# Graph attention with residual and layer norm on eight cores: first-pass sums sorted into high and low halves and added by an accumulating transfer, the residual too, and comparisons one unit further ahead from unit 30

## The chip, the cores and the metric

The kernel runs on all 8 cores of one Trainium2 chip, each core on its own 1024 of the 8192 nodes, with no traffic between the cores. The metric is the device time of the slowest core in microseconds. A core has TensorE (PE), VectorE (DVE), ScalarE (ACT) and GpSimd (POOL); SP and POOL issue most of the transfers.

## The reference

Every node attends to its neighbours with 4 heads of 32 features each:

```python
h = (x @ W.T).reshape(n, 4, 32)
C = alpha_src[None] + alpha_dst[:, None]          # per pair of nodes and head
tau = adj.T[..., None] * exp(max(0.2 * C, C))
z = einsum('mnh,nhf->mhf', adj.T * tau / tau.sum(axis=1), h)
out = layernorm(x + z.reshape(n, 128) + bias)
```

The exponential of the larger of two terms is split: where C is above zero one factorisation into a source part and a target part holds, elsewhere another. So a core needs, for each target, the sum over its neighbours of one set of source vectors, and the sum over those neighbours with positive C of both sets.

## The kernel before

**Tiling.** The 8192 sources are 64 tiles of 128; two tiles are a unit. There are two passes, each over 32 units and two heads, so units 0 to 31 are the first pass and units 32 to 63 (`TOTAL` is 64) the second. The core's 1024 targets are 8 blocks, and each block has one of the 8 PSUM banks for its sums. A unit costs PE 48 matmuls (`products`): for 8 blocks and 2 tiles, one with the plain adjacency (L365) and two with the masks of the two heads (L369). In the first pass unit 31 runs block by block, and `close_block` follows each block; the second pass's `open_block` waits until ScalarE has copied that block's sums out (`sums_out`). The last three units of the second pass run block by block too.

**Masks.** The mask of a unit holds four pieces (tile and head). DVE makes one or two by comparing (`compare_unit`, L532), ACT makes the rest with a sign function (`signs`, L403), and DVE then ANDs all four with the adjacency (`pack_unit`, L543), which PE waits for. `vector_pairs` gives DVE two pieces in units 32 to 36, one in 37 to 45, and from 46 on two in even units and one in odd ones. There are 9 mask buffers. In the loop over k, DVE compares for unit `k + LEAD`, makes low parts and products where a new part is due, packs unit k, and then may do one step of the end of the first pass.

**Values.** The value vectors come in parts of 4 units. DVE multiplies (`product`, L659), ACT or a transfer casts to fp16, and DVE subtracts the cast from the product to get the low half (`low_parts`, L648), so a matmul has high and low halves side by side. From part 10 on the cast is a transfer issued by POOL (L877), and `low_parts` waits for its landing.

**End of the first pass.** ACT copies the 8 banks into `raw` (L456), each with 3 sets of 2 halves of 66 columns. DVE then spreads eight steps over units 36 to 43, one behind each pack (`end_first_pass`): add the low halves to the high ones, combine, weigh, add, invert, divide, add the residual, statistics. POOL adds the bias to the residual `x_res` by an accumulating transfer (L881) behind the cast of part 11. The rest of the work on the second pass is at the end of the kernel, by groups of blocks.

Of the kernel before, what the change touches and what calls it, by code (L numbers as in the profile page):

```python
# [9 lines left out]
ALU = mybir.AluOpType  # L10
# [4 lines left out]
P = 128  # L15
# [3 lines left out]
def gat_residual_layernorm(nc, xT, x_own, adj, weights, bias, out):  # L19
# [3 lines left out]
    PASSES = 2  # L23
    HP = HEADS // PASSES
# [57 lines left out]
    BIAS_BEHIND = 11  # L82
    SUMS_AT = 1
    FIRST_ENDS = 8
    ENDS_AT = 4
# [17 lines left out]
    with ctx:  # L103
# [23 lines left out]
        raw = hp[:, 0, 0:BLKS * SETS * 2 * PW].rearrange("p (b k c) -> p b k c", b=BLKS, k=SETS)  # L127
# [96 lines left out]
        res_biased = sem("res_biased")  # L224
        zeros_ready = sem("zeros_ready")
# [12 lines left out]
        def block_sums(b):  # L238
            return ps[:, b, 0:SETS * 2 * PW].rearrange("p (k c) -> p k c", k=SETS)

        def totals(own):
            return raw[:, own, HP, 0:RW].rearrange("p b (h v) -> p b h v", h=HP)

        def masked(own, k):
            return raw[:, own, 0:HP, k * VW:(k + 1) * VW]
# [148 lines left out]
        def _(act):  # L394
# [59 lines left out]
            def evacuate(b):  # L454
                act.wait_ge(sums_done, b + 1)
                nc.scalar.copy(raw[:, b, :, :], block_sums(b)).then_inc(sums_out, 1)  # L456
# [30 lines left out]

            act.wait_ge(first_end, FIRST_ENDS)
            for b0, nb in GROUPS:
                for b in range(b0, b0 + nb):  # L490
                    act.wait_ge(sums_done, BLKS + b + 1)
                    nc.scalar.copy(raw[:, b, :, PW:2 * PW], block_sums(b)[:, :, PW:2 * PW]).then_inc(low_out, 1)  # L492
# [4 lines left out]
        def _(dve):  # L497
# [178 lines left out]
            def end_first_pass(at):  # L676
                total = totals(everything)
                if at == 0:
                    dve.wait_ge(sums_out, BLKS)
                    last = nc.vector.tensor_tensor(raw[:, :, :, 0:PW], raw[:, :, :, 0:PW], raw[:, :, :, PW:2 * PW], ALU.add)  # L680
                elif at == 1:
                    dve.wait_ge(first_end, 1)
                    for h in range(HP):
                        last = nc.vector.scalar_tensor_tensor(total[:, :, h, :], total[:, :, h, :], FLAG, masked(everything, 0)[:, :, h, :],
                                                              ALU.mult, ALU.subtract)
                elif at == 2:
                    dve.wait_ge(weights_ready, 1)
                    dve.wait_ge(first_end, 2)
                    last = nc.vector.tensor_tensor(total, total, weights_of(everything, 0), ALU.mult)
                elif at == 3:  # L690
                    dve.wait_ge(first_end, 3)
                    last = nc.vector.tensor_tensor(total, total, masked(everything, 1), ALU.add)
                elif at == 4:
                    dve.wait_ge(first_end, 4)
                    last = nc.vector.reciprocal(rden[:, :, :], total[:, :, :, FO])
                elif at == 5:
                    dve.wait_ge(first_end, 5)
                    last = nc.vector.tensor_tensor(first, total[:, :, :, 0:FO], rden[:, :, :].unsqueeze(3).to_broadcast([P, BLKS, HP, FO]), ALU.mult)
# [20 lines left out]
            for k in range(max(2, len(PACKS_AT)), TOTAL):  # L719
                compare_unit(k + LEAD)  # L720
                if k == WEIGHTS_AT:
                    dve.wait_ge(dcol_copied, BLKS // CH)
                    nc.vector.tensor_tensor(w_m[:, :, :], d_col[:, :, :], mxa[:, 0:HEADS].unsqueeze(2).to_broadcast([P, HEADS, BLKS]),
                                            ALU.add).then_inc(weights_shifted, 1)
                if k + 1 in PART_UNIT[2:PARTS]:
                    n = PART_OF[k + 1]
                    low_parts(n)
                    if n + 1 < PARTS:
                        product(n + 1)
                pack_unit(k)  # L730
                if 0 <= k - UNITS - ENDS_AT < FIRST_ENDS:
                    end_first_pass(k - UNITS - ENDS_AT)
# [16 lines left out]
            def add_parts(e):  # L749
                own = own_of(e)  # L750
                dve.wait_ge(low_out, own.stop)
                sums = ps[:, own, 0:SETS * 2 * PW].rearrange("p b (k c) -> p b k c", k=SETS)
                step(e, nc.vector.tensor_tensor(raw[:, own, :, 0:PW], sums[:, :, :, 0:PW], raw[:, own, :, PW:2 * PW], ALU.add))  # L753

            def subtract_masked(e):
                own = own_of(e)
                after_step(e)
                for h in range(HP):
                    last = nc.vector.scalar_tensor_tensor(totals(own)[:, :, h, :], totals(own)[:, :, h, :], FLAG,
                                                          masked(own, 0)[:, :, h, :], ALU.mult, ALU.subtract)  # L760
# [12 lines left out]
            def invert(e):
                own = own_of(e)
                after_step(e)
                step(e, nc.vector.reciprocal(rden[:, own, :], totals(own)[:, :, :, FO]))

            def divide(e):
                own = own_of(e)
                after_step(e)  # L780
                step(e, nc.vector.tensor_tensor(y[:, own, LAST].rearrange("p b (h v) -> p b h v", h=HP), totals(own)[:, :, :, 0:FO],
                                                rden[:, own, :].unsqueeze(3).to_broadcast([P, own.stop - own.start, HP, FO]), ALU.mult))

            def residual(e):
                own = own_of(e)
                after_step(e)
# [48 lines left out]
        def _(pool):  # L835
# [37 lines left out]
            for n in range(CAST_FROM, PARTS):  # L873
# [4 lines left out]
                if n == BIAS_BEHIND:  # L878
# [3 lines left out]
                                   accum_op=ALU.add).then_inc(res_biased, 16)  # L882

# [39 lines left out]
```

## Time and profile before

| | us |
|---|---|
| median of 3 runs (lowest, highest) | 233.47 (233.41, 233.67) |
| time of the profiled execution | 233.22 |
| span of its slowest core, core 0 | 231.5 |
| spans of the eight cores | 229.7 to 231.5 |
| PE busy in the span | 211.0 (91%) |
| DVE busy | 210.7 (91%) |
| ACT busy | 195.5 (84%) |
| POOL busy | 29.0 (13%) |

The busy times are unions: matmuls overlap in their pipeline. The profiled execution's own time is 1.7 us over its span, and 0.25 us under the median of the runs.

### The profile page before, as it was taken

How to read it: one execution, taken by the hardware profiler on the slowest of the kernel's cores; microseconds unless marked ns; L12 is line 12 of the kernel's file. 1: busy time of each engine (PE TensorE's matmuls, PEld its weight loads, DVE VectorE, ACT ScalarE, POOL GpSimd, SP SyncE). 2: the span in 40 equal slices, each digit the busy share in tenths (PEclk: the TensorE clock that was granted, in tenths of full speed). 3: DMA queues.
4: the chain of work that ended last, by engine and by line, in shares of the span. 5: the costliest groups of instructions: out<-in, count | busy, mean ns of one | idle time of the engine just before them, and what ended most of it. 6: DMA issues, size and time to landing. Idle time of an engine off the chain costs nothing.

```text
span 231.4 us, 7366 instructions; the slowest of 8 cores (229.7 to 231.5 us)
## 1 busy us (share of the span) xinstructions
PE 211.0 (91%) x3301; PEld 202.7 (88%) x3301; DVE 210.7 (91%) x307; ACT 195.5 (84%) x220; POOL 29.0 (13%) x56
## 2 busy tenths in 40 slices
PE   6998899699999999999997999799899999999920
PEld 5687749599999999999997999799899999999920
DVE  1399889999999999898989999999999999997793
ACT  2279957799999999999995999999999999991340
POOL 2033919500000000000000031000000000000111
PEclk9999999999999999999999999999999999999985
DMA  6999999999999999999982018020202112000002
GB/s 146 285 298 108 81 89 84 74 80 86 85 86 87 86 90 84 87 85 90 85 123 54 17 36 108 0 50 8 43 3 50 20 33 45 4 3 3 0 25 68
DMA packets 9952, 16.72 MB, mean 72 GB/s; under 512 B 832, under 2 KB 4160, under 8 KB 9536
## 3 DMA queue, kind: packets, MB, share of 16 engines
q0 software_dynamic: 6656, 10.81, 51.0%
q1 hardware_dynamic: 3120, 5.31, 8.2%
q8 instruction: 26, 0.43, 0.8%
q10 hardware_dynamic: 144, 0.13, 0.2%
q14 instruction: 6, 0.05, 0.1%
HBM read 38.47 MB, written 0.52 MB: 169 GB/s over the span
## 4 chain that ended last, share of the span: by engine, by line
DVE 50%; PE 27%; issue 14%; ACT 4%; DMA 2%; another core or an unknown queue 1%; POOLq 0%; POOL 0%; DVEq 0%
DVE mask L543 17%; DVE mask L532 17%; PE ps L369 14%; PE ps L365 7%; DVE vals L648 4%; DVE fbuf L659 4%; PE ps L312 3%; PE ps L292 2%; ACT mask L403 2%; ACT hp L419 2%; DMA w_att<-in_weights 2%; DVE hp L680 1%; DVE hp L753 1%; DVE fbuf L625 0%
## 5 line engine op out<-in xcount | busy, mean ns | idle before, releaser
L369 PE MATMUL ps<-vals,mask 128*128 128x132 f16 x2048 | 180.1, 219 | 0.0
L403 ACT ACTIVATE mask<-d_bc,s_all 128x1024 fp8e4<-128x1024 f32 x158 | 166.6, 1156 | 0.0
L369 PEld LDWEIGHTS ps<-vals,mask 128*128 128x128 fp8e4 x2048 | 159.0, 96 | 0.0
L365 PE MATMUL ps<-vals,adj_low 128*128 128x132 f16 x512 | 90.0, 221 | 4.3 <-DVE mask L543 4.2
L365 PE MATMUL ps<-vals,x_all 128*128 128x132 f16 x512 | 89.7, 221 | 1.5 <-DVE mask L543 1.4
L532 DVE TENSOR_SCALAR mask<-d_bc,neg_s 128x1024 fp8e4<-128x1024 f32 x98 | 70.5, 748 | 0.7 <-ACT hp L419 0.7
L365 PEld LDWEIGHTS ps<-vals,adj_low 128*128 128x128 fp8e4 x512 | 49.2, 96 | 5.2 <-DVE mask L543 2.9
L365 PEld LDWEIGHTS ps<-vals,x_all 128*128 128x128 fp8e4 x512 | 49.2, 96 | 1.8 <-DVE mask L543 1.8
L543 DVE SCALAR_TENSOR_TENSOR mask<-mask,x_all 128x1024 int32<-128x1024 int32 x32 | 39.0, 1223 | 2.7 <-DMA x_all<-in_adj 2.7
L543 DVE SCALAR_TENSOR_TENSOR mask<-mask,adj_low 128x1024 int32<-128x1024 int32 x32 | 38.9, 1217 | 0.0
L877 POOL DMA_DIRECT2D vals<-fbuf x7 | 3.7, 534 | 145.6 <-DVE fbuf L659 145.6
L659 DVE TENSOR_TENSOR fbuf<-hp,e 128x1056 f32<-128x1056 f32 (+1 forms) x16 | 19.5, 1218 | 0.0
L648 DVE TENSOR_TENSOR vals<-fbuf,vals 128x1056 f16<-128x1056 f32 (+1 forms) x16 | 19.5, 1218 | 0.0
L312 PEld LDWEIGHTS ps<-w_rhs,x_all 128*128 128x128 f32 x128 | 15.3, 190 | 4.1 <-ACT hp L419 2.3
L312 PE MATMUL ps<-w_rhs,x_all 128*128 128x132 f32 (+1 forms) x128 | 16.6, 282 | 1.7 <-ACT hp L419 1.7
L854 POOL DMA_DIRECT2D adj_low<-in_adj x16 | 9.8, 635 | 17.0 <-DMA x_all<-in_xT 17.0
L445 ACT CAST vals<-fbuf 128x1056 f16<-128x1056 f32 (+1 forms) x9 | 9.1, 1012 | 2.8 <-DVE fbuf L659 1.5
L492 ACT COPY hp<-ps 128x198 f32<-128x198 f32 x8 | 2.6, 324 | 10.2 <-PE ps L349 10.2
L419 ACT COPY hp<-ps 128x528 f32<-128x528 f32 x16 | 9.4, 626 | 1.4 <-PE ps L312 1.4
L854 POOL DMA_DIRECT2D x_all<-in_adj x16 | 8.9, 590 | 3.6 <-PE ps L292 3.6
L563 DVE TENSOR_REDUCE x_top<-x_all 128x1 f32<-128x2048 f32 (+2 forms) x6 | 9.2, 1566 | 0.0
L292 PE MATMUL ps<-x_all,w_rhs 128*128 128x512 f32 x16 | 9.1, 688 | 0.0
(88 smaller groups left out, 72.8 us busy)
## 6 DMA issues: line engine op xcount, KB each, us to landing
adj_low<-in_adj POOLq DMA_DIRECT2D x16, 256.0 KB, 25.4
x_all<-in_adj POOLq DMA_DIRECT2D x16, 256.0 KB, 62.3
x_all<-in_xT SPq DMA_DIRECT2D x3, 1024.0 KB, 13.5
vals<-fbuf POOLq DMA_DIRECT2D x7, 264.0 KB, 2.9
x_all<-in_xT SPq DMA_DIRECT2D x2, 256.0 KB, 4.3
x_all<-in_xT SPq DMA_DIRECT2D x1, 512.0 KB, 7.6
x_res<-in_x_own SPq DMA_DIRECT2D x1, 512.0 KB, 6.5
x_res<-bias_bc POOLq DMA_DIRECT2D x1, 512.0 KB, 6.5
```

Source lines behind the costliest of these rows:

```text
L292: nc.tensor.matmul(ps[:, bank, :], w_rhs[:, ROW + h:ROW + h + 1].to_broadcast([P, P]), x_all[:, half * PIECE:(half + 1) * PIECE], start=Tr ...
L312: last = nc.tensor.matmul(ps[:, HBANKS[c % len(HBANKS)] + j // 2, j % 2 * HSTEP:j % 2 * HSTEP + cols], x_all[:, t * P:(t + 1) * P], w_rhs[ ...
L365: nc.tensor.matmul(ps[:, b, HP * 2 * PW:SETS * 2 * PW].rearrange("p (l h v) -> p l h v", l=2, h=HP), adj_unit(u)[:, j, m], v.rearrange("p ...
L369: last = nc.tensor.matmul(ps[:, b, h * 2 * PW:(h + 1) * 2 * PW].rearrange("p (l w) -> p l w", l=2), mask8[:, k % NMASK, h, j, m], v[:, :, ...
L403: return nc.scalar.activation(mask8[:, k % NMASK, h, j, :], d_bc[:, i * HP + h, :], ACT.Sign, bias=s_all[:, at:at + 1], saturate=False)
L419: nc.scalar.copy(hp[:, :, c * CH * RW:(c + 1) * CH * RW].rearrange("p s (t w) -> p t s w", t=CH), tiles[:, :, 0:ROW].rearrange("p t (s w) ...
L532: last = nc.vector.tensor_scalar(mask8[:, k % NMASK, h, j, :], d_bc[:, i * HP + h, :], neg_s[:, at:at + 1], 0.5, ALU.is_gt, ALU.subtract, ...
L543: nc.vector.scalar_tensor_tensor(flags, flags, SIGN_SHIFT, adj_words.unsqueeze(1).to_broadcast([P, HP, UT * OWN // 4]), ALU.logical_shift_ ...
L563: nc.vector.tensor_reduce(x_top[:, loads:loads + 1], x_all[:, starts[loads]:starts[loads + 1]], axis=AX.X, op=ALU.max, apply_absolute_valu ...
L648: nc.vector.tensor_tensor(vals[:, n % NV, 1, 0:tiles, :], factors(n, 0, tiles), vals[:, n % NV, 0, 0:tiles, :], ALU.subtract).then_inc(lo_ ...
L659: nc.vector.tensor_tensor(fbuf[:, n % NF, 0:shape[1], :, :], hq[:, q, :].unsqueeze(2).to_broadcast(shape), e12[:, q, :].unsqueeze(3).to_br ...
L854: pool.dma_start(adj_unit(u), adj[u]).then_inc(a_loaded[u], 16)
```

## The change

Four things change.

- `raw` is laid out with all high halves first and all low halves behind them. ACT's copies write both in one instruction as before, in the new order. The sum of the halves of the first pass is made by an accumulating transfer that POOL issues behind the cast of part 10 (`ADDS_BEHIND`), and no longer by DVE; it waits for all eight copies. The bias transfer comes right behind it, and so ahead of the cast of part 11.
- The residual of the first pass is added to `y` by another accumulating transfer, behind the cast of part 12, after the division.
- The six steps that stay on DVE stand behind the packs of units 37, 38, 39, 40, 41 and 45 (`FIRST_ENDS`). The first waits for `parts_added`, the last for `res_added`.
- From k = 30 on DVE compares three units ahead (`LEAD_GROWS`). ACT copies the sums out behind the signs of unit 34, one unit later than before (`SUMS_AT`).

```diff
     LEAD = 2
+    LEAD_GROWS = (30,)
-    BIAS_BEHIND = 11
-    SUMS_AT = 1
-    FIRST_ENDS = 8
-    ENDS_AT = 4
+    ADDS_BEHIND = 10
+    SUMS_AT = 2
+    FIRST_ENDS = [5, 6, 7, 8, 9, 13]
+    RES_ADD_BEHIND = 12
...
-        raw = hp[:, 0, 0:BLKS * SETS * 2 * PW].rearrange("p (b k c) -> p b k c", b=BLKS, k=SETS)
+        raw = hp[:, 0, 0:BLKS * SETS * 2 * PW].rearrange("p (b l c) -> p b l c", b=BLKS, l=2)
...
-                nc.scalar.copy(raw[:, b, :, :], block_sums(b)).then_inc(sums_out, 1)
+                nc.scalar.copy(parts(b), block_sums(b)).then_inc(sums_out, 1)
...
+            def compared_to(k):
+                return k + 1 + LEAD + sum(k >= grows for grows in LEAD_GROWS)
...
                 if at == 0:
-                    dve.wait_ge(sums_out, BLKS)
-                    last = nc.vector.tensor_tensor(raw[:, :, :, 0:PW], raw[:, :, :, 0:PW], raw[:, :, :, PW:2 * PW], ALU.add)
+                    dve.wait_ge(parts_added, 16)
+                    for h in range(HP):
+                        last = nc.vector.scalar_tensor_tensor(by_head(total)[:, :, h, :], by_head(total)[:, :, h, :], FLAG,
+                                                              masked(everything, 0)[:, :, h, :], ALU.mult, ALU.subtract)
...
-                elif at == 6:
-                    dve.wait_ge(res_biased, 16)
-                    dve.wait_ge(first_end, 6)
-                    last = nc.vector.tensor_tensor(y[:, :, 0:HP * FO], y[:, :, 0:HP * FO], x_res[:, :, 0:HP * FO], ALU.add)
                 else:
-                    dve.wait_ge(first_end, 7)
+                    dve.wait_ge(res_added, 16)
...
-                compare_unit(k + LEAD)
+                for n in range(compared_to(k - 1), compared_to(k)):
+                    compare_unit(n)
...
-                if n == BIAS_BEHIND:
+                if n == ADDS_BEHIND:
+                    pool.wait_ge(sums_out, BLKS)
+                    pool.dma_start(raw[:, :, 0, :], raw[:, :, 1, :], accum_op=ALU.add).then_inc(parts_added, 16)
                     pool.wait_ge(bias_loaded, 16)
                     pool.wait_ge(res_loaded, 16)
                     pool.dma_start(x_res[:, :, :], bias_bc[:, :].unsqueeze(1).to_broadcast([P, BLKS, FEAT]),
                                    accum_op=ALU.add).then_inc(res_biased, 16)
+                if n == RES_ADD_BEHIND:
+                    pool.wait_ge(first_end, 5)
+                    pool.wait_ge(res_biased, 16)
+                    pool.dma_start(y[:, :, 0:HP * FO], x_res[:, :, 0:HP * FO], accum_op=ALU.add).then_inc(res_added, 16)
```

The order of DVE's instructions at the pass boundary before, from the pack of unit 29 to that of unit 32 (L532 compares, L543 packs, L648 and L659 make low parts and a product):

```order
L543 SCALAR_TENSOR_TENSOR mask<-mask,x_all 128x1024
L532 TENSOR_SCALAR mask<-d_bc,neg_s 128x1024 x2
L543 SCALAR_TENSOR_TENSOR mask<-mask,x_all 128x1024
L532 TENSOR_SCALAR mask<-d_bc,neg_s 128x1024 x2
L648 TENSOR_TENSOR vals<-fbuf,vals 128x1056
L659 TENSOR_TENSOR fbuf<-hp,e 128x1056
L543 SCALAR_TENSOR_TENSOR mask<-mask,x_all 128x1024
L532 TENSOR_SCALAR mask<-d_bc,neg_s 128x1024 x2
L543 SCALAR_TENSOR_TENSOR mask<-mask,adj_low 128x1024
```

The same stretch of the changed kernel, where the lines are L545, L556, L661 and L672:

```order
L556 SCALAR_TENSOR_TENSOR mask<-mask,x_all 128x1024
L545 TENSOR_SCALAR mask<-d_bc,neg_s 128x1024 x4
L556 SCALAR_TENSOR_TENSOR mask<-mask,x_all 128x1024
L545 TENSOR_SCALAR mask<-d_bc,neg_s 128x1024 x2
L661 TENSOR_TENSOR vals<-fbuf,vals 128x1056
L672 TENSOR_TENSOR fbuf<-hp,e 128x1056
L556 SCALAR_TENSOR_TENSOR mask<-mask,x_all 128x1024
L545 TENSOR_SCALAR mask<-d_bc,neg_s 128x1024 x2
L556 SCALAR_TENSOR_TENSOR mask<-mask,adj_low 128x1024
```

Two comparisons have moved ahead of the pack of unit 30; every later pack has one unit's comparisons more in front of it.

POOL's queue before, from the last loads of the adjacency on:

```order
L854 DMA x_all<-in_adj 128x2048 x16
L877 DMA vals<-fbuf 128x1056 x2
L881 DMA x_res<-bias_bc 128x8x128
L877 DMA vals<-fbuf 128x1056 x5
L887 TENSOR_TENSOR rstd<-rstd,halfpow 128x2
```

POOL's queue of the changed kernel, where L889 is the cast, L892 the sum of the halves, L895 the bias and L900 the residual:

```order
L866 DMA x_all<-in_adj 128x2048 x16
L889 DMA vals<-fbuf 128x1056
L892 DMA hp<-hp 128x8x198
L895 DMA x_res<-bias_bc 128x8x128
L889 DMA vals<-fbuf 128x1056 x2
L900 DMA y<-x_res 128x8x64
L889 DMA vals<-fbuf 128x1056 x4
L905 TENSOR_TENSOR rstd<-rstd,halfpow 128x2
```

Two accumulating transfers now stand between the casts of parts 10 and 11, and a third between those of parts 12 and 13.

## Rows read from the trace of the kernel before

**Rows 1.** Spans and granted TensorE clock, two of the eight cores.

```profile
core 0: 231.5 us, clock 0.984
core 1: 229.7 us, clock 0.989
```

**Rows 2.** Timeline of PE, core 0: start, length, [idle before]; units 30, 31, 39, 43, 44.

```profile
121.87 0.22 PE L365 MATMUL ps<-vals,x_all 128*128 128x132 f16 x1
...
126.29 0.23 PE L365 MATMUL ps<-vals,x_all 128*128 128x132 f16 x1 [1.47 <-DVE mask L543]
...
150.36 0.23 PE L365 MATMUL ps<-vals,adj_low 128*128 128x132 f16 x1 [1.20 <-DVE mask L543]
...
161.80 0.23 PE L365 MATMUL ps<-vals,adj_low 128*128 128x132 f16 x1
...
165.36 0.22 PE L365 MATMUL ps<-vals,adj_low 128*128 128x132 f16 x1 [0.60 <-DVE mask L543]
```

**Rows 3.** Stretches of PE, L369 alone (32 of these matmuls are a unit).

```profile
168.15:209.95 41.80, 41.80 (x482) 37.26 (x480) 1.00 0.11 22
...
126.29:150.36 24.07, 22.80 (x256) 19.85 (x256) 1.00 0.31 47
```

**Rows 4.** Timeline of DVE, core 0, from the pack of unit 29 to that of 31.

```profile
117.65 1.23 DVE L543 SCALAR_TENSOR_TENSOR mask<-mask,x_all 128x1024 int32<-128x1024 int32 x1 [1.08 <-DMA x_all<-in_adj]
118.79 1.41 DVE L532 TENSOR_SCALAR mask<-d_bc,neg_s 128x1024 fp8e4<-128x1024 f32 x2
120.21 1.23 DVE L543 SCALAR_TENSOR_TENSOR mask<-mask,x_all 128x1024 int32<-128x1024 int32 x1
121.35 1.41 DVE L532 TENSOR_SCALAR mask<-d_bc,neg_s 128x1024 fp8e4<-128x1024 f32 x2
122.67 1.25 DVE L648 TENSOR_TENSOR vals<-fbuf,vals 128x1056 f16<-128x1056 f32 x1
...
125.01 1.22 DVE L543 SCALAR_TENSOR_TENSOR mask<-mask,x_all 128x1024 int32<-128x1024 int32 x1
```

**Rows 5.** Timeline of DVE, core 0, second pass: steps that leave or move.

```profile
139.46 1.81 DVE L680 TENSOR_TENSOR hp<-hp 128x1584 f32<-128x1584 f32 x1
141.18 0.75 DVE L532 TENSOR_SCALAR mask<-d_bc,neg_s 128x1024 fp8e4<-128x1024 f32 x1
...
146.75 1.25 DVE L648 TENSOR_TENSOR vals<-fbuf,vals 128x1056 f16<-128x1056 f32 x1
...
156.93 0.68 DVE L702 TENSOR_TENSOR y<-y,x_res 128x512 f32<-128x512 f32 x1
157.53 0.74 DVE L532 TENSOR_SCALAR mask<-d_bc,neg_s 128x1024 fp8e4<-128x1024 f32 x1
...
161.66 1.10 DVE L706 BATCH_NORM_STATS2 stats<-y 128x6 f32<-128x64 f32 x8
162.69 1.40 DVE L532 TENSOR_SCALAR mask<-d_bc,neg_s 128x1024 fp8e4<-128x1024 f32 x2
...
172.39 1.22 DVE L543 SCALAR_TENSOR_TENSOR mask<-mask,adj_low 128x1024 int32<-128x1024 int32 x1
```

**Rows 6.** Timeline of ACT, core 0, at the copies out of PSUM.

```profile
126.86 3.24 ACT L456 COPY hp<-ps 128x396 f32<-128x396 f32 x8 [2.85 <-PE ps L349]
129.91 45.89 ACT L403 ACTIVATE mask<-d_bc,s_all 128x1024 fp8e4<-128x1024 f32 x44
```

**Rows 7.** Timeline of POOL, core 0: the cast of part 11 and the bias.

```profile
136.91 0.53 POOL L877 DMA_DIRECT2D vals<-fbuf  x1 [10.99 <-DVE fbuf L659]
137.44 2.07 POOL L881 DMA_DIRECT2D x_res<-bias_bc  x1
```

**Rows 8.** Transfers: median time from issue to landing.

```profile
vals<-fbuf POOLq DMA_DIRECT2D x7, 264.0 KB, 2.9
...
x_res<-bias_bc POOLq DMA_DIRECT2D x1, 512.0 KB, 6.4
```

**Rows 9.** The stretch in which the bias transfer moves; the last two columns are DMA share and GB/s.

```profile
140.10:143.60 3.50, 3.50 (x65) 3.50 (x62) 3.50 (x5) 3.50 (x5) 0.00 (x0) 1.00 1.25 157
```

**Rows 10.** Timeline of DVE, core 1: the pack of unit 30.

```profile
118.44 1.23 DVE L543 SCALAR_TENSOR_TENSOR mask<-mask,x_all 128x1024 int32<-128x1024 int32 x1 [0.66 <-DMA x_all<-in_adj]
```

More of the change, by code:

```diff
@@ L224, in gat_residual_layernorm @@
         res_biased = sem("res_biased")
+        parts_added = sem("parts_added")
+        res_added = sem("res_added")
         zeros_ready = sem("zeros_ready")
@@ L238, in block_sums, with parts, by_head @@
         def block_sums(b):
-            return ps[:, b, 0:SETS * 2 * PW].rearrange("p (k c) -> p k c", k=SETS)
+            return ps[:, b, 0:SETS * 2 * PW].rearrange("p (k l c) -> p l k c", k=SETS, l=2)
+        def parts(b):
+            return raw[:, b, :, :].rearrange("p l (k c) -> p l k c", k=SETS)
         def totals(own):
-            return raw[:, own, HP, 0:RW].rearrange("p b (h v) -> p b h v", h=HP)
+            return raw[:, own, 0, 2 * RW:3 * RW]
         def masked(own, k):
-            return raw[:, own, 0:HP, k * VW:(k + 1) * VW]
+            return raw[:, own, 0, 0:HP * PW].rearrange("p b (h n v) -> p b h n v", h=HP, n=2)[:, :, :, k, :]
+        def by_head(sums):
+            return sums.rearrange("p b (h v) -> p b h v", h=HP)
         def weights_of(own, i):
@@ L491, in _ @@
                     act.wait_ge(sums_done, BLKS + b + 1)
-                    nc.scalar.copy(raw[:, b, :, PW:2 * PW], block_sums(b)[:, :, PW:2 * PW]).then_inc(low_out, 1)
+                    nc.scalar.copy(parts(b)[:, 1, :, :], block_sums(b)[:, 1, :, :]).then_inc(low_out, 1)
             for e in range(SCALAR_NORMS):
@@ L681, in end_first_pass @@
                 elif at == 1:
+                    dve.wait_ge(weights_ready, 1)
                     dve.wait_ge(first_end, 1)
-                    for h in range(HP):
-                        last = nc.vector.scalar_tensor_tensor(total[:, :, h, :], total[:, :, h, :], FLAG, masked(everything, 0)[:, :, h, :],
-                                                              ALU.mult, ALU.subtract)
+                    last = nc.vector.tensor_tensor(by_head(total), by_head(total), weights_of(everything, 0), ALU.mult)
@@ L693, in end_first_pass @@
                 elif at == 4:
                     dve.wait_ge(first_end, 4)
[L695 to L698, printed above, removed]
-                elif at == 6:
-                    dve.wait_ge(res_biased, 16)
-                    dve.wait_ge(first_end, 6)
-                    last = nc.vector.tensor_tensor(y[:, :, 0:HP * FO], y[:, :, 0:HP * FO], x_res[:, :, 0:HP * FO], ALU.add)
+                    last = nc.vector.tensor_tensor(first, by_head(total)[:, :, :, 0:FO], rden[:, :, :].unsqueeze(3).to_broadcast([P, BLKS, HP, FO]), ALU.mult)
@@ L751, in add_parts @@
                 dve.wait_ge(low_out, own.stop)
-                sums = ps[:, own, 0:SETS * 2 * PW].rearrange("p b (k c) -> p b k c", k=SETS)
-                step(e, nc.vector.tensor_tensor(raw[:, own, :, 0:PW], sums[:, :, :, 0:PW], raw[:, own, :, PW:2 * PW], ALU.add))
+                mine = raw[:, own, :, :].rearrange("p b l (k c) -> p b l k c", k=SETS)
+                high = ps[:, own, 0:SETS * 2 * PW].rearrange("p b (k l c) -> p b l k c", k=SETS, l=2)[:, :, 0, :, :]
+                step(e, nc.vector.tensor_tensor(mine[:, :, 0, :, :], high, mine[:, :, 1, :, :], ALU.add))
             def subtract_masked(e):
@@ L758, in subtract_masked @@
                 for h in range(HP):
-                    last = nc.vector.scalar_tensor_tensor(totals(own)[:, :, h, :], totals(own)[:, :, h, :], FLAG,
+                    last = nc.vector.scalar_tensor_tensor(by_head(totals(own))[:, :, h, :], by_head(totals(own))[:, :, h, :], FLAG,
                                                           masked(own, 0)[:, :, h, :], ALU.mult, ALU.subtract)
@@ L765, in weigh @@
                 after_step(e)
-                step(e, nc.vector.tensor_tensor(totals(own), totals(own), weights_of(own, PASSES - 1), ALU.mult))
+                step(e, nc.vector.tensor_tensor(by_head(totals(own)), by_head(totals(own)), weights_of(own, PASSES - 1), ALU.mult))
             def add_masked(e):
@@ L770, in add_masked @@
                 after_step(e)
-                step(e, nc.vector.tensor_tensor(totals(own), totals(own), masked(own, 1), ALU.add))
+                step(e, nc.vector.tensor_tensor(by_head(totals(own)), by_head(totals(own)), masked(own, 1), ALU.add))
             def invert(e):
@@ L775, in invert @@
                 after_step(e)
-                step(e, nc.vector.reciprocal(rden[:, own, :], totals(own)[:, :, :, FO]))
+                step(e, nc.vector.reciprocal(rden[:, own, :], by_head(totals(own))[:, :, :, FO]))
             def divide(e):
@@ L780, in divide @@
                 after_step(e)
-                step(e, nc.vector.tensor_tensor(y[:, own, LAST].rearrange("p b (h v) -> p b h v", h=HP), totals(own)[:, :, :, 0:FO],
+                step(e, nc.vector.tensor_tensor(y[:, own, LAST].rearrange("p b (h v) -> p b h v", h=HP), by_head(totals(own))[:, :, :, 0:FO],
                                                 rden[:, own, :].unsqueeze(3).to_broadcast([P, own.stop - own.start, HP, FO]), ALU.mult))
@@ L785, in residual @@
                 own = own_of(e)
+                dve.wait_ge(res_biased, 16)
                 after_step(e)
```

11 lines of the change are left out of this document (5 added, 6 removed).

## The prediction

> **What bounds the kernel now.** I read the cores first: core 0 is the slowest at 231.5 us, core 1 ends 1.8 us sooner, with the clock at 0.98 of full or more in both [rows 1]. Then PE's timeline. From unit 45 to unit 60 it does 15 units in 41.80 us, 2.787 us each, with no gap [rows 3], so there PE is the bound and nothing that DVE or ACT saves can count. Before that PE waits for packs [rows 2], and the time that can be had is the sum of those gaps:
>
> - Unit 30 starts at 121.87; one unit later is 124.66, but unit 31 starts at 126.29: a gap of 1.63.
> - From 126.29 to 150.36 there are 256 L369 matmuls, 8 units [rows 3]. They need 8 x 2.787 = 22.30, and the 16 one-column matmuls that close and open blocks some 0.4 more. 24.07 less 22.7 leaves a gap of 1.36 ahead of unit 39.
> - Units 39 to 42 take 11.15, so unit 43 could start at 161.51 and starts at 161.80: 0.28. Unit 44 could start at 164.59 and starts at 165.36: 0.77.
>
> The last three, 2.41 together, lie in the stretch where DVE does the eight steps of the end of the first pass. The first lies ahead of it, where core 0's pack 29 waited 1.08 for its adjacency [rows 4]. DVE has no idle time from 118.79 on to its last pack, so whatever leaves DVE brings packs forward, and whatever is put in delays them.
>
> **What leaves DVE.** Times are from start to start. The sum of the halves: 139.46 to 141.18, 1.72. The residual: 156.93 to 157.53, 0.60. The statistics, 161.66 to 162.69, 1.03, move from behind pack 43 to behind pack 45 [rows 5]. The three stood behind packs 36, 42 and 43; the other five steps stay behind packs 37 to 41. So pack 37 and all behind it gain 1.72, pack 43 and on 2.32, and packs 44 and 45 3.35.
>
> **What the longer lead puts in.** It removes no work; each pack from 30 on has one unit's comparisons more in front of it. Two comparisons are 1.32 (121.35 to 122.67) [rows 4], one is 0.66. Unit 30's pack could start at 120.11 + 1.32 = 121.43 in place of 120.21, where it had waited 0.10 for its load: 1.22 later. Pack 31 has the same two comparisons more (unit 34's for unit 33's), so it starts at 126.23 in place of 125.01 and PE, which waits for it, starts unit 31 at 127.51. Unit 30 itself starts 0.8 later too, which the wait for 31 swallows. This is the price: **+1.22** on core 0. There is no cover for it, since PE already waited here.
>
> **Does DVE's gain come through behind that?** I move each pack by -0.10, plus the comparisons of unit k+3, less what has left, and set it against PE, which now runs from 127.51:
>
> - Unit 39: PE arrives at 127.51 + 22.7 = 150.2. The pack had ended at 150.3, and moves by -0.10 + 0.66 - 1.72 = -1.16, to 149.1. The gap of 1.36 is gone.
> - Unit 43: PE 161.4. The pack had ended just before 161.80 and moves by -0.10 + 1.32 - 2.32 = -1.10, to 160.6. Gone.
> - Unit 44: PE 164.2. The pack, at 165.2, moves by -0.10 + 0.66 - 3.35 = -2.79, to 162.4. Gone.
> - Unit 47: PE 172.5. Pack 47 had ended at 173.61 (172.39 + 1.22 [rows 5]), moves by -0.10 + 1.32 - 2.32 = -1.10 to 172.51, and PE starts 0.06 behind a pack. The two meet here: 0.04 lost.
>
> **Other engines.** ACT's copies start 0.57 behind unit 31 and take 3.24 [rows 6]. With unit 31 at 127.51 they run from 128.08 to 131.3. The two signs of unit 34 now come ahead of them, in the 2.85 of waiting, so unit 35's signs start at 131.1 where they started at 132.0: ACT is 0.9 earlier while packs move by up to 1.2 in the stretch in which it makes three pieces a unit. At 1.043 a piece (45.89/44) its tightest place is unit 45, done at 131.13 + 31 x 1.043 = 163.5, just ahead of its pack. PE's opening of banks waits for the copies as before; nothing moves there. The tail only reads other strides with the same counts. I take 0 for all of it.
>
> **The transfers.** Three are issued where one was. The trace has one of the kind: the bias, 1024 rows of 512 B, costs POOL 2.07 to issue [rows 7], lands 6.4 behind its issue [rows 8] and moves in 3.5 us at 157 GB/s [rows 9]. The sum of the halves has 1024 rows of 792 B. Bounds: 3.5 us if the row count alone matters, 5.4 if bytes do (3.5 x 792/512), 7.0 if each row goes as two packets. I take 5.4: a cast of 264 KB lands 2.9 behind its issue [rows 8], of which 0.53 is the issue, 0.6 passes before it moves (the bias is issued by 139.5 and moves from 140.1) and 0.3 before it has landed, so it moves in 1.5, faster than the bias. Longer rows don't cost more than in proportion. The chain: last copy 131.3, issue (0.3 behind, as I put it) from 131.6 to 133.7, moving from 134.3 to 139.6, landed 139.9. DVE asks for it behind pack 37, which had ended at 141.18 + 0.66 + 1.14 = 143.0 and ends at 141.8: 1.9 to spare. The bias is issued by 135.8 and moves from 139.6 to 143.1. The cast of part 11 can be issued at 137.5 (136.91 [rows 7] and the 0.56 that DVE is late there), but stands behind both; it moves for 1.5 and lands at 144.9. DVE wants it for low parts at 146.75 - 1.16 = 145.6 [rows 5]: **0.7 to spare**. This is the narrowest place of the change; late by more than that, DVE stalls and pack 47 has nothing to give. The residual's transfer has from the division near 154 to pack 45's end at 164.8, and needs about 6.4.
>
> **Sum.** -2.41 + 1.22 + 0.04 = -1.15. On the profile's own time, 233.22 - 1.15 = 232.1; the median of the runs stands 0.25 above that profile, so 232.3. Other cores, as core 1, had pack 30 wait 0.66 for its load [rows 10], which hides half of the added comparisons; they gain 1.7 and stay behind core 0. A measurement of this kernel can tell about 0.2%, 0.47 us, from no change.
>
> **Rivals.**
>
> 1. The transfers are late: the cast of part 11 sits behind two accumulates. With the 7.0 us of two packets a row it lands 0.9 too late, the gain shrinks to 0.25, and the time is 233.2: no change that can be told. For it: one queue takes them in order, and the bias used to come behind this cast. Against it: 0.7 to spare by bytes.
> 2. The same mechanism past its tipping point, the case that ends slower. When issue and movement of the two together take 0.7 + 1.15 = 1.85 us more than I have it, the change gives nothing; at 2.3 more it is slower by 0.2%. A sum that moves at two thirds of the bias's rate per byte (8.1 us) and 0.7 more in the two issues give 3.4 more, so 2.7 late: 233.5 - 1.15 + 2.7 = 235.0. Nothing in the rows says that an accumulate slows with the length of a row, but they have one length only. A milder form is that DVE's comparisons hold up POOL while it issues: three of them, at up to 0.66 each, lie in the two issues, 2.0 more in all, and the cast is 1.3 late: 233.6. The 2.07 of the bias had comparisons beside it too, so part of this is in my price. The Trainium skill (SBUF — State Buffer, the single rule on the port pair that VectorE and GpSimd share) says just this: a `tensor_scalar` in its two-port mode locks GpSimd out for the whole instruction, and descriptor writing starves. No row of this trace shows it by itself.
> 3. The longer lead costs nothing, because loads are late anyway: then the gain is all 2.3 us, 231.2. The loads of core 1 point this way, those of core 0, the slowest, do not.
>
> **How the numbers follow.** The sum as worked out: 0.62. Rival 3: 0.07. Rival 1, no change: 0.16. Rival 2: 0.15. Faster is then 0.69, within 0.2% 0.16, slower 0.15. The range goes from rival 3 to the near part of rival 2: 231.3 to 233.9. The likeliest case's own range, with the bounds of 3.5 and 6 us for the sum and a few tenths for core 0's loads, is 231.9 to 232.8.
>
> **What would show it.** Right: PE's wait ahead of unit 31 grows from 1.6 to about 2.0 with 0.8 ahead of unit 30; no wait ahead of units 39, 43 and 44; at most 0.1 ahead of 47; L680 and L702 absent from DVE; no wait of DVE for a transfer behind pack 37 or at the low parts of part 11; those land near 139.9 and 144.9. Wrong: a wait of L661 for `vals<-fbuf`, a wait of DVE for `parts_added`, or a new PE gap behind unit 47.

## The result and the profile after

The changed kernel takes 232.98 us, the kernel before 233.57 (medians of all 18 runs of each). The ratio of the undisturbed runs, those in which no die held a lower clock for most of the kernel (11 with a median of 232.65, and 13 with 233.32), is **0.9968, interval 0.9954 to 0.9981**. That is 0.75 us faster (0.4 to 1.1). The forecast was 1.15 us.

The cores of the profiled execution of the changed kernel:

```profile
core 0: 230.0 us, clock 0.986
core 3: 229.4 us, clock 0.984
core 4: 230.6 us, clock 0.975
core 6: 230.7 us, clock 0.986
```

The slowest is core 6. PE's timeline there, at the starts of units 30, 31, 39, 43, 44 and 47, answers to [rows 2]:

```profile
122.57 0.23 PE L378 MATMUL ps<-vals,x_all 128*128 128x132 f16 x1 [0.45 <-DVE mask L556]
...
127.37 0.23 PE L378 MATMUL ps<-vals,x_all 128*128 128x132 f16 x1 [1.84 <-DVE mask L556]
...
150.07 0.22 PE L378 MATMUL ps<-vals,adj_low 128*128 128x132 f16 x1
...
161.22 0.22 PE L378 MATMUL ps<-vals,adj_low 128*128 128x132 f16 x1
...
164.01 0.22 PE L378 MATMUL ps<-vals,adj_low 128*128 128x132 f16 x1
...
172.55 0.23 PE L378 MATMUL ps<-vals,adj_low 128*128 128x132 f16 x1
```

The waits ahead of units 39, 43 and 44 are gone. The wait ahead of 31 has grown to 127.37 - 122.57 - 2.79 = 2.01, with 0.6 ahead of unit 30. The new wait is ahead of unit 47: it starts 8.54 behind unit 44, of which three units are 8.36, so 0.18. The same stretch as windows of PE, from unit 31 to the end of the last product, first core 0 of the kernel before (L365 alone), then core 6 of the changed one (L378 alone):

```profile
126.29:221.44 95.15, 92.76 (x528) 50.68 (x528) 1.00 0.16 28
...
127.37:220.27 92.90, 92.65 (x528) 50.68 (x528) 1.00 0.27 40
```

It takes 92.90 us, where the kernel before took 95.14 to 95.15 on each of its eight cores. I use this length below, for it takes the loads out, which differ from core to core. What the stretch gained was partly spent ahead of it: over the eight cores unit 31 starts at 126.4 on average, where it started at 125.3.

DVE on core 6, from the pack of unit 29, answers to [rows 4]:

```profile
117.50 1.23 DVE L556 SCALAR_TENSOR_TENSOR mask<-mask,x_all 128x1024 int32<-128x1024 int32 x1 [0.85 <-DMA x_all<-in_adj]
118.64 2.74 DVE L545 TENSOR_SCALAR mask<-d_bc,neg_s 128x1024 fp8e4<-128x1024 f32 x4
121.29 1.22 DVE L556 SCALAR_TENSOR_TENSOR mask<-mask,x_all 128x1024 int32<-128x1024 int32 x1
...
126.09 1.22 DVE L556 SCALAR_TENSOR_TENSOR mask<-mask,x_all 128x1024 int32<-128x1024 int32 x1
...
132.15 0.81 DVE L545 TENSOR_SCALAR mask<-d_bc,neg_s 128x1024 fp8e4<-128x1024 f32 x1
...
134.01 0.81 DVE L545 TENSOR_SCALAR mask<-d_bc,neg_s 128x1024 fp8e4<-128x1024 f32 x1
...
138.21 0.74 DVE L545 TENSOR_SCALAR mask<-d_bc,neg_s 128x1024 fp8e4<-128x1024 f32 x1
...
145.57 1.24 DVE L661 TENSOR_TENSOR vals<-fbuf,vals 128x1056 f16<-128x1056 f32 x1
```

Four comparisons stand ahead of pack 30, and DVE has no wait for a transfer at 141.8 or at the low parts of part 11 (145.57; the forecast was 145.6). Two comparisons, at 132.15 and 134.01, are longer than the others. POOL on core 6 tells why, and answers to [rows 7]:

```profile
131.48 1.88 POOL L892 DMA_DIRECT2D hp<-hp  x1 [4.48 <-ACT hp L469]
132.42 2.79 POOL L895 DMA_DIRECT2D x_res<-bias_bc  x1
137.45 0.58 POOL L889 DMA_DIRECT2D vals<-fbuf  x1 [2.23 <-DVE fbuf L672]
```

POOL issues from 131.48 to 135.22, forecast 131.6 to 135.8. The transfers of core 6:

```profile
hp<-hp POOLq DMA_DIRECT2D x1, 792.0 KB, 8.8
...
x_res<-bias_bc POOLq DMA_DIRECT2D x1, 512.0 KB, 11.5
y<-x_res POOLq DMA_DIRECT2D x1, 256.0 KB, 4.5
```

The sum lands at 140.3 (131.48 + 8.8), forecast 139.9. From issue to landing that is 8.8 where the forecast had 8.3, so the price by bytes was 0.5 short. The cast of part 11 landed at 145.2, forecast 144.9, with 0.3 to spare.

Three other cores show what was not foreseen. Core 0 got its adjacency early. Its ACT, DVE and PE:

```profile
117.05 10.50 ACT L416 ACTIVATE mask<-d_bc,s_all 128x1024 fp8e4<-128x1024 f32 x10
127.45 3.16 ACT L469 COPY hp<-ps 128x396 f32<-128x396 f32 x8
```

```profile
144.44 1.26 DVE L661 TENSOR_TENSOR vals<-fbuf,vals 128x1056 f16<-128x1056 f32 x1 [0.34 <-DMA vals<-fbuf]
```

```profile
171.84 0.23 PE L378 MATMUL ps<-vals,adj_low 128*128 128x132 f16 x1 [0.85 <-DVE mask L556]
```

ACT has no idle time before its copies. Its signs for unit 34, now ahead of the copies, last until 127.45, 1.7 behind the start of unit 31 (125.77) in place of 0.57. The sum is issued that much later, DVE waits 0.34 for the cast, 0.2 for signs later on, and unit 47 comes 1.0 late. Core 1, as early, shows that ACT alone is enough. Its DVE has no wait for the cast, only these two for signs:

```profile
153.91 1.23 DVE L556 SCALAR_TENSOR_TENSOR mask<-mask,adj_low 128x1024 int32<-128x1024 int32 x1 [0.38 <-ACT mask L416]
...
163.27 1.23 DVE L556 SCALAR_TENSOR_TENSOR mask<-mask,adj_low 128x1024 int32<-128x1024 int32 x1 [0.21 <-ACT mask L416]
```

Its stretch behind unit 31 is 93.78 us, that of core 0 93.79. Core 4 stood still for 2.01 ahead of unit 31, then its clock fell. Its windows (PE, PEld, DVE, ACT, POOL, then PEclk):

```profile
124.00:126.00 2.00, 0.16 (x3) 0.06 (x2) 2.00 (x3) 0.43 (x1) 0.53 (x1) 1.00 0.00 0
126.00:128.00 2.00, 2.00 (x30) 2.00 (x31) 2.00 (x3) 1.34 (x3) 0.00 (x0) 0.74 0.73 135
128.00:130.00 2.00, 2.00 (x24) 2.00 (x21) 2.00 (x4) 1.47 (x3) 0.00 (x0) 0.50 0.00 0
130.00:132.00 2.00, 2.00 (x37) 2.00 (x36) 2.00 (x3) 1.77 (x3) 0.49 (x1) 0.90 0.03 8
```

At 1.2 GHz unit 31 takes 4.58 us in place of 3.02. ACT's copies stretch with it, and the cast lands 1.05 after DVE wants it. That wait costs nothing more: PE has no wait behind unit 31 on this core, and its stretch of 94.28 is 92.90 plus the 1.56 of unit 31, less the 0.18 ahead of unit 47.

### The profile page after: what moved, and what is told of

Its sections match the earlier page's. It is cut to its first block, busy times and chain, and to the rows that moved or that the text cites. A ratio compares the mean times of both kernels' runs of the same rounds, so it can differ in the third digit from the quotient of the medians.

```text
span 230.6 us, 7369 instructions; the slowest of 8 cores (229.4 to 230.7 us)
## 1 busy us (share of the span) xinstructions
PE 210.4 (91%) x3301; PEld 203.2 (88%) x3301; DVE 208.9 (91%) x305; ACT 196.2 (85%) x220; POOL 31.7 (14%) x58
## 4 chain that ended last, share of the span: by engine, by line
PE 43%; DVE 36%; issue 11%; ACT 4%; DMA 2%; another core or an unknown queue 1%; POOLq 0%; POOL 0%; DVEq 0%
PE ps L382 25%; PE ps L378 13%; DVE mask L545 12%; DVE mask L556 12%; DVE fbuf L672 3%; DVE vals L661 3%; PE ps L325 3%; ACT mask L416 2%; ACT hp L432 2%; DMA w_att<-in_weights 2%; PE ps L305 2%; DVE hp L764 1%; DVE fbuf L638 1%; DVE neg_s L567 0%
## 5 line engine op out<-in xcount | busy, mean ns | idle before, releaser
L378 PE MATMUL ps<-vals,x_all 128*128 128x132 f16 x512 | 90.8, 222 | 3.0 <-DVE mask L556 3.0
L378 PE MATMUL ps<-vals,adj_low 128*128 128x132 f16 x512 | 89.8, 221 | 2.4 <-DVE mask L556 2.4
L545 DVE TENSOR_SCALAR mask<-d_bc,neg_s 128x1024 fp8e4<-128x1024 f32 x98 | 70.2, 745 | 0.5 <-ACT hp L432 0.5
L378 PEld LDWEIGHTS ps<-vals,x_all 128*128 128x128 fp8e4 x512 | 49.7, 97 | 3.3 <-DVE mask L556 3.3
L378 PEld LDWEIGHTS ps<-vals,adj_low 128*128 128x128 fp8e4 x512 | 49.2, 96 | 2.8 <-issue 1.5
L556 DVE SCALAR_TENSOR_TENSOR mask<-mask,x_all 128x1024 int32<-128x1024 int32 x32 | 38.8, 1220 | 2.9 <-DMA x_all<-in_adj 2.9
L556 DVE SCALAR_TENSOR_TENSOR mask<-mask,adj_low 128x1024 int32<-128x1024 int32 x32 | 38.9, 1215 | 0.0
L889 POOL DMA_DIRECT2D vals<-fbuf x7 | 3.8, 546 | 131.6 <-DVE fbuf L672 131.6
L661 DVE TENSOR_TENSOR vals<-fbuf,vals 128x1056 f16<-128x1056 f32 (+1 forms) x16 | 19.5, 1216 | 1.0 <-DMA vals<-fbuf 1.0
L672 DVE TENSOR_TENSOR fbuf<-hp,e 128x1056 f32<-128x1056 f32 (+1 forms) x16 | 19.5, 1216 | 0.0
L866 POOL DMA_DIRECT2D adj_low<-in_adj x16 | 9.2, 603 | 17.1 <-DMA x_all<-in_xT 17.1
L305 PE MATMUL ps<-x_all,w_rhs 128*128 128x512 f32 x16 | 7.9, 605 | 0.0
```

The costliest lines, as they stand in the source:

```text
L305: nc.tensor.matmul(ps[:, bank, :], w_rhs[:, ROW + h:ROW + h + 1].to_broadcast([P, P]), x_all[:, half * PIECE:(half + 1) * PIECE], start=Tr ...
L378: nc.tensor.matmul(ps[:, b, HP * 2 * PW:SETS * 2 * PW].rearrange("p (l h v) -> p l h v", l=2, h=HP), adj_unit(u)[:, j, m], v.rearrange("p ...
L545: last = nc.vector.tensor_scalar(mask8[:, k % NMASK, h, j, :], d_bc[:, i * HP + h, :], neg_s[:, at:at + 1], 0.5, ALU.is_gt, ALU.subtract, ...
L556: nc.vector.scalar_tensor_tensor(flags, flags, SIGN_SHIFT, adj_words.unsqueeze(1).to_broadcast([P, HP, UT * OWN // 4]), ALU.logical_shift_ ...
L661: nc.vector.tensor_tensor(vals[:, n % NV, 1, 0:tiles, :], factors(n, 0, tiles), vals[:, n % NV, 0, 0:tiles, :], ALU.subtract).then_inc(lo_ ...
L672: nc.vector.tensor_tensor(fbuf[:, n % NF, 0:shape[1], :, :], hq[:, q, :].unsqueeze(2).to_broadcast(shape), e12[:, q, :].unsqueeze(3).to_br ...
```

## The experiments

Theory A is that of the forecast: packs that leave sooner on DVE are worth their waits on PE, the longer lead costs 1.2 at unit 31, the transfers just fit; with it, that the long gap at unit 31 brings the clock down on some cores. Theory B is that what is missing of the gain went to the transfers. The first four experiments ran on one chip, where the kernel before had a median of 234.8 over its undisturbed runs.

**The lead at two.**

```diff
-    LEAD_GROWS = (30,)
+    LEAD_GROWS = ()
```

> The changed kernel with the lead kept at two units throughout. Theory A (the longer lead costs 1.2 us at unit 31 on the slow cores and, through the longer gap of PE there, now and then a stretch at half clock): the gap ahead of unit 31 falls from 2.0 to 1.6 us or less, no core drops to the 1.2 GHz level in mid kernel, and the time is 1.2 to 1.6 us under the changed kernel, 231.4 to 231.8 us. Theory B (what is missing of the gain went to the transfers, the cast of part 11 landing late): the time stays within 0.3 us of the changed kernel's 233.0.

Ratio 0.9932 (0.9905 to 0.9958), four undisturbed runs of 232.9 to 233.7, against 0.9968 (0.9954 to 0.9981) with the longer lead on another chip. A's 1.2 to 1.6 us would be a ratio of 0.990 to 0.992, so the gain is nearer 0.8 us, and the two intervals just overlap. On this same chip the two kernels below that keep the longer lead have medians of 234.1 and 234.0, this one 233.1. One of 32 cores had a mean clock under 0.981, against 9 of 88 in the changed kernel, and 7 of 112 in the kernel before beside it.

The packs of units 29 and 30 ended 2.5 us apart, in place of 3.8, and the gap ahead of unit 31 was 0.5 to 1.9, the larger where packs had waited longer for their loads. Behind it the stretch took 93.2 on core 1, 0.3 more than with the longer lead, for a wait of 0.35 ahead of unit 35. So by the packs the lead costs 1.2 and gives 0.3 back, 0.9 in all. B had this time within 0.3 us of the changed kernel's, and is not borne out as the main cause; the changed kernel itself was not timed on this chip.

**The longer lead alone, on the kernel before.**

```diff
+    LEAD_GROWS = (30,)
...
-                compare_unit(k + LEAD)
+                for n in range(compared_to(k - 1), compared_to(k)):
+                    compare_unit(n)
```

> The kernel before with the longer lead from unit 30 alone, no transfer added. Theory A: every pack from unit 30 to 33 is 1.2 us later, the waits ahead of units 39, 43 and 44 stay, so the kernel is 1.2 us slower than before, 234.8 us, more where a core falls to half clock behind the gap of 2 us or more. Theory B: comparisons only change places, so the time is that of before, 233.6 us.

Ratio 1.0058 (1.0035 to 1.0082), 1.4 us slower (0.8 to 1.9). The forecast mechanism is there, with 2.01 ahead of unit 31 on all eight cores. The stretch behind unit 31 is 0.5 longer too, 95.65 on core 1, and its DVE shows the reason:

```profile
134.01 1.23 DVE L544 SCALAR_TENSOR_TENSOR mask<-mask,adj_low 128x1024 int32<-128x1024 int32 x1 [0.45 <-ACT mask L404]
```

With ACT's copies still ahead of unit 34's signs, DVE now gets to that pack before ACT. The signs that the change moves ahead of the copies pay for this.

**The bias behind the cast of part 11.**

```diff
                     pool.dma_start(raw[:, :, 0, :], raw[:, :, 1, :], accum_op=ALU.add).then_inc(parts_added, 16)
+                if n == ADDS_BEHIND + 1:
                     pool.wait_ge(bias_loaded, 16)
```

> The changed kernel with the bias transfer behind the cast of part 11 instead of ahead of it. Theory A: only cores whose VectorE waited 0.3 to 1.0 us for that cast gain; the time of the slowest core moves by 0 to 0.3 us, 232.7 to 233.0. Theory B: the cast lands 3.5 us sooner, and the slowest core gains at least 0.5 us, 232.5 or less.

Ratio 0.9977 (0.9948 to 1.0006). The cast lands 5.0 behind its issue on its core 0, in place of 7.8 on core 6 of the changed kernel, and no core waits for it; all eight take 92.83 or 92.84 behind unit 31, which is 0.07 less than 92.90. None of the eight was early in this profile, so it does not show what the order is worth on such a core. 8 of 72 cores had a mean clock under 0.981, and in 5 of 9 executions one of those was the slowest. The ratio is inconclusive for the time; on a late core B's half a microsecond is not there.

**Zeros in the gap.**

```diff
+    FILL = 14
...
+                if i == 0:
+                    for _ in range(FILL):
+                        nc.tensor.matmul(ps[:, 0, 0:P], zeros16[:, :], zeros16[:, :], start=False, stop=False, skip_group_check=True)
                 for b in range(BLKS):
                     for u in range(UNITS - EDGE[i], UNITS):
```

> The changed kernel with 14 matmuls of zeros (some 0.8 us) on PE ahead of its wait for unit 31, which add zeros to an open bank. Theory A: the stretch in which PE stands still there shrinks from 2.0 to 1.2 us and no core falls to the 1.2 GHz level in mid kernel; executions whose slowest core had such a fall get up to 0.8 us shorter, the median gains 0.1 to 0.4 us. Cores with a gap under 0.8 us get up to 0.8 us later and are not the slowest. Rival: the falls have nothing to do with this gap and come as often as in the changed kernel, one core in ten.

Ratio 0.9966 (0.9943 to 0.9989). None of 56 cores had a mean clock under 0.981, against 8 of 72 in the experiment before it on the same chip, which has the same gap without the zeros. With the cores at full clock of the other executions it is 1 of 82 against 11 of 96. Unit 31 started as late as ever, 1.83 to 2.01 behind the end of unit 30, 2.01 on most of the eight cores. So filling the gap makes the falls rarer. But the kernel before, in the same rounds and without this edit, had 7 of 112, so what the change itself added to them is not shown. The median is 234.0, where the experiment before it, which differs in the place of the bias as well, has 234.1: a gain that this can't tell from none.

**Four kernels at 0.81 of the clock.** The next four ran on a chip that granted 0.81 for some 160 us of nearly every execution, the kernel before as well.

> The changed kernel as it is, to have it on the chip and in the rounds of the runs beside it. Both theories: 0.9952 to 0.9981 of the kernel before, as measured; behind unit 31 all cores run alike and end 92.9 us after unit 31 starts, 1.0 less on cores whose VectorE did not wait for the cast of part 11.

> The changed kernel with one more accumulating transfer, 1024 rows of 528 bytes into columns that nobody reads, ahead of the cast of part 11. Theory A (the cast of part 11 stands behind the accumulates, with a few tenths to spare, and pack 47 has nothing to give): the cast lands 3.5 to 4.5 us later, VectorE waits 3 to 4 us at the low parts of part 11, PE waits some 2.5 us ahead of unit 39 and the rest ahead of unit 47, and the kernel is 3 to 4 us slower than the changed one. Rival: such a delay is covered by what VectorE is ahead, and the time stays within 0.5 us.

> The changed kernel with the sum of the halves back on VectorE behind the pack of unit 36, and no transfer for it; all else as changed. Theory A: 1.72 us come back on every pack from 37 to 47, unit 47 starts 1.7 us later (1.4 if the waits for the cast and the stretched comparisons had cost 0.3), so the kernel is 1.4 to 1.7 us slower than the changed one and slower than or level with the kernel before. Rival: the sum on VectorE cost little, what was gained came from the residual and the moved steps, and the time rises by less than 0.6 us.

> A version meant to beat both: the changed kernel with the lead at two, the bias behind the cast of part 11, the statistics behind the pack of unit 60, and from unit 15 on the pack of a unit ahead of the low parts and the product that fall due with it. Theory A: packs 31, 35, 39, 43 and 47, the five that PE waited for, end 2.3 us sooner, so behind unit 31 no gap over 0.6 us is left and the gap ahead of 31 is gone; the slowest core ends 3 to 4 us under that of the kernel before, ratio 0.983 to 0.988. Rival: the wait only goes over to units 32, 36, 40 and 48, whose packs stay where they were and which need the low parts, and the gain over the changed kernel is under 1 us.

The ratios are 1.0020, 1.0021, 1.0009 and 1.0021, each known to within 0.0017 either way: nothing is gained, and three of the four are 0.2% slower than before. PE is late at each unit there (3.25 us a unit), DVE is 11 us ahead at unit 31, and even a wait of 4.3 us for the cast in the second kernel costs PE nothing. It agrees with the first step of the forecast from the other side: what leaves DVE counts only where PE waits. The four expectations were for the full clock and stay untested by these runs.

**One more transfer, again** (the second of the four).

```diff
+                    pool.dma_start(hp[:, 0, BLKS * SETS * 2 * PW:TILES * RW].rearrange("p (b c) -> p b c", b=BLKS),
+                                   raw[:, :, 1, 0:2 * PW], accum_op=ALU.add).then_inc(more_added, 16)
```

> The kernel of e6 once more, for the same reason: the changed kernel with one more accumulating transfer ahead of the cast of part 11. Theory A: the cast lands 4 us later (149 us and more), VectorE waits 3.5 to 4.3 us at the low parts of part 11, PE waits some 2.5 us ahead of unit 39 and the rest ahead of unit 47, unit 31's start to PE's end takes 96.5 us in place of 92.9, and the kernel is slower than before by 1%, ratio 1.008 to 1.014. Rival: what VectorE is ahead covers it, and the ratio is that of the change, 0.997.

Of its profile only cores 0 to 3 had the full clock; the ratio is not of use. DVE on core 1:

```profile
147.25 1.26 DVE L663 TENSOR_TENSOR vals<-fbuf,vals 128x1056 f16<-128x1056 f32 x1 [3.11 <-DMA vals<-fbuf]
```

The stretch behind unit 31 takes 96.2 on that core, 3.3 more than 92.9 and 3.1 more than core 3 of the changed kernel, which had as short a gap ahead of unit 31. A transfer of 1024 rows ahead of the cast goes to the end of the kernel nearly whole, as A had it; the cast landed 147.2 and not 149, since this core had started sooner. The theory's ratio of 1.008 to 1.014 was not measured. On cores 0, 2 and 3 the gap ahead of unit 39 was followed by a fall of the clock. PE and the windows of core 0:

```profile
150.88 0.23 PE L379 MATMUL ps<-vals,adj_low 128*128 128x132 f16 x1 [2.20 <-DVE mask L558]
```

```profile
149.00:151.00 2.00, 0.12 (x2) 0.12 (x3) 2.00 (x3) 2.00 (x3) 0.56 (x1) 1.00 0.00 0
151.00:153.00 2.00, 2.00 (x23) 2.00 (x22) 2.00 (x3) 2.00 (x3) 0.00 (x0) 0.58 0.78 147
153.00:155.00 2.00, 2.00 (x23) 2.00 (x21) 2.00 (x4) 2.00 (x3) 0.00 (x0) 0.56 0.00 0
```

**The sum on VectorE, again** (the third of the four).

```diff
-                    pool.wait_ge(sums_out, BLKS)
-                    pool.dma_start(raw[:, :, 0, :], raw[:, :, 1, :], accum_op=ALU.add).then_inc(parts_added, 16)
...
+                if k - UNITS == 4:
+                    dve.wait_ge(sums_out, BLKS)
+                    nc.vector.tensor_tensor(raw[:, :, 0, :], raw[:, :, 0, :], raw[:, :, 1, :], ALU.add).then_inc(parts_added, 16)
```

> The kernel of e7 once more, for the same reason: the changed kernel with the sum of the halves on VectorE again behind pack 36. Theory A: pack 47 and with it PE's end comes 1.4 to 1.7 us later, unit 31's start to PE's end takes 94.3 to 94.6 us in place of 92.9, and the ratio to the kernel before is 1.003 to 1.006. Rival: the waits for the cast and the stretched comparisons ate what the transfer had saved, the stretch takes 93.5 us or less, and the ratio is 1.000 or less.

Ratio 1.0062 (1.0038 to 1.0086), from three undisturbed runs. Behind unit 31 the stretch takes 94.8 on core 1, 1.9 more than in the changed kernel. Three of eight cores had a fall of the clock behind their gap of 2.0, and the stretch is 94.8 on them too: what the fall took from unit 31, the waits ahead of units 39 and 43 gave back. A fall costs time only where PE would not have waited later. PE's waits on core 1, at units 39 and 47:

```profile
150.02 0.23 PE L378 MATMUL ps<-vals,adj_low 128*128 128x132 f16 x1 [0.88 <-DVE mask L556]
```

```profile
173.39 0.23 PE L378 MATMUL ps<-vals,adj_low 128*128 128x132 f16 x1 [0.55 <-DVE mask L556]
```

1.72 of the 1.9 is the sum, the rest a comparison stretched beside the bias's issue (pack 33 ends 0.34 later), less what two comparisons were stretched in the changed kernel. A holds: without the sum's transfer the rest of the change is slower than before.

**The pack first** (the fourth of the four, twice more): the lead at two, the bias behind the cast, the statistics behind pack 60, and

```diff
+                if k >= 15:
+                    pack_unit(k)
                 if k + 1 in PART_UNIT[2:PARTS]:
...
-                pack_unit(k)
+                if k < 15:
+                    pack_unit(k)
```

> The version of e8 once more, since its runs all fell in a stretch of 0.81 of the clock. At the full clock, as before: packs 31, 35, 39, 43 and 47 end 2.3 us sooner, no PE gap over 0.6 us is left behind unit 31 and none ahead of it, and the ratio to the kernel before is 0.983 to 0.988. Rival: the waits go over to units 32, 36, 40 and 48, and the ratio stays at 0.993 or more, what the lead at two gave.

> The version of e8 and e9 a third time, for its time at the full clock: in e9 the four cores at that clock spanned 229.7 to 230.1 us, with no PE gap over 0.6 us behind unit 32. Theory A: what is left ahead of PE's end is the waits for the adjacency around units 27 and 28, so the ratio to the kernel before is 0.984 to 0.992. Rival: the late loads set the end whatever DVE does, and it is level with the kernel with the lead at two, 0.993.

Neither gave a ratio. On the second chip the one execution with all cores undisturbed took 233.1, against 234.4 to 235.0 for the kernel before. Over dies at the full clock the slowest core had a median of 231.3 (9 dies) against 232.65 (16). In the profile, another execution, PE's waits for packs on core 1, from 90 us on, are down to the first line here, and the longer of the two is the second:

```profile
PE ps L379 <- DVE mask L557: 0.8, 2, 0.6
```

```profile
212.32 0.23 PE L379 MATMUL ps<-vals,x_all 128*128 128x132 f16 x1 [0.61 <-DVE mask L557]
```

No gap is left ahead of units 31, 39, 43 and 47. But unit 32 comes 0.45 later than in the changed kernel and unit 40 0.35, as the rival of the first expectation had it, and the wait at 212.32 is new. It is for the pack of unit 63, which now has the statistics in front of it. So the stretch behind unit 31 takes 94.3 on this core, more than the 92.9 of the changed kernel, and what is gained lies ahead of it. The version is some 1.3 us better than before on that measure; the lead at two is 1.75 better on the same one on its chip (230.95 against 232.7), so nothing shows that this version is the better of the two. The version with the best ratio to the kernel before is the one with the lead at two; neither version was timed on one chip with the changed kernel.

## Why the prediction was right, and where it was off

- **PE is the bound and its waits are the gain.** Right. The three waits of 2.41 are gone; the stretch behind unit 31 is 2.25 shorter (95.15 to 92.90), 0.12 short of 2.41 - 0.04. With the clock at 0.81, where PE waits for no pack, the gain is gone.
- **The lead costs 1.22 at unit 31.** Right in mechanism and size: pack 30 to pack 31 is unchanged, the gap is 2.01 as forecast, and over eight cores unit 31 starts 1.13 later. The lead alone makes the kernel before 1.4 us slower, 0.45 of it a wait for ACT that the change doesn't have on a late core.
- **Unit 47 meets its pack, 0.04 lost.** The size was off: 0.18 on core 6, because two comparisons ran 0.06 longer each beside POOL's issues. Pack 47 ended 45.18 behind pack 31 where the sum had 45.06. With the bias behind the cast one comparison is stretched, and the two are 45.11 apart.
- **The transfers.** The order was right, POOL's two issues took 3.7 us where the forecast had 4.2, and the sum landed 0.5 later behind its issue than in proportion to its bytes. The margin of 0.7 was 0.3. The extra transfer shows that beyond it nearly each microsecond goes to the end, so rivals 1 and 2 had the right place and the wrong size. The milder form of rival 2, comparisons that hold POOL up by 2.0, did not happen: it was the comparisons that grew.
- **ACT at no cost: the step that failed.** The forecast put the copies 0.57 behind unit 31 and unit 34's signs in ACT's idle time. That is core 0 of the profile before, whose loads were late, and core 6 now. On a core whose loads are early ACT has no such idle time. There the copies come 1.7 behind unit 31, DVE waits 0.34 for the cast and 0.2 for signs (core 0) or 0.6 for signs alone (core 1), and unit 47 comes 1.0 late: the stretch takes 93.8. One of these waits is at the pack of unit 45, which the forecast had called ACT's tightest place.
- **"Other cores gain 1.7 and stay behind".** Wrong. Cores 0 and 1 of the profile after reach 230.0 and 230.3, level with the rest, and any core may be the slowest in the next execution.
- **The fall of the clock was not in the forecast.** The gap of 2.0 is followed on some cores by 3.4 us at 1.2 GHz, and core 4 loses 1.4 by it (94.3 behind unit 31). In 4 of 11 undisturbed runs of the changed kernel the slowest core had a mean under 0.981. The kernel before had such cores too, in 3 of 14 runs on the other chip.
- **The range.** Its lower end, 231.3, is 0.1 above the 231.2 that rival 3 gives. Nothing hangs on it.

ACT on early cores, the other cores and the falls can each have turned 1.15 into 0.75; that they did is not shown, and the interval, 0.4 to 1.1, comes close to the forecast. The kernel with zeros in the gap had fewer falls and no gain that can be told, so how the missing 0.4 divides among them stays open.

## What to carry to other kernels

Add up an engine's waits in the stretch where it could be the bound, then ask for each moved instruction which pack, or other product, now stands behind it: the same edit took away 2.25 us and put in 1.1 to 1.2, and a version without the second part was 0.9 us faster than two others with it on the same chip. Do the arithmetic for the earliest core too, since an idle time that hides an instruction on the late core may not exist there. When a transfer takes work from a full engine, its lateness is felt at whatever stands behind it in the queue, here the cast of part 11 with 0.3 us to spare, before it is felt at its own reader.

## What the runs showed of the hardware

- While POOL issued an accumulating transfer, a comparison of 0.74 to 0.75 us on VectorE took 0.81 (core 6, above), 0.9 to 1.0 on other cores, and up to 1.18 with the lead at two; before, with the bias issued beside it at 137.44 to 139.51, none was over 0.75. The residual's issue, 1.6 us, stretched none. The Trainium skill (SBUF — State Buffer, the single rule on the shared port pair) says that between a VectorE instruction in a two-port mode and GpSimd, whichever issues first gets the pair for its whole instruction and the other is blocked. The trace agrees that VectorE can be the one that pays. It doesn't show one side standing still for all of the other's work: the comparisons grew by 0.06 to 0.43 us each beside issues of 1.6 to 2.8 us. On core 4, where none grew, the issue of the sum took 2.16, where it took 1.88 on core 6.
- 1024 accumulating rows within SBUF land 4.5 us behind their issue at 256 B a row, 6.4 at 512 B and 8.8 at 792 B, while 264 KB of casting rows land in 2.9.
- Falls to 1.2 GHz in mid kernel came behind stretches in which PE stood still for 2.0 us or more: one core of the changed kernel, one with the lead alone, three with the sum on VectorE, three of four with the extra transfer (2.3 and more), and two with the pack first (2.1 in each, ahead of unit 24 or 28, where the packs had waited for loads of the adjacency). Most cores with a gap of 2.0 didn't fall: of 27 such gaps in the profiles five were followed by a fall, one in eight with the lead alone and none of seven with the bias later. One fall cost 1.4 us in the changed kernel, 1.2 with the lead alone, and nothing with the sum on VectorE.
- A core's mean clock counts falls only roughly: core 4 with the sum on VectorE had one and a mean of 0.982.
